# Decoder layer on eight cores: graph biases as columns times the identity, own mask and residual selected on TensorE

### What is the reference?

```python
x = layernorm(x + attention(x))                      # 16 heads of 16, causal
x = layernorm(x + vmap(per_graph)(ctx, x))           # x is the adjacency matrix here
x = layernorm(x + moe_ffn(x))                        # 16 experts of 176, top 4, and a shared one of 704

def gat_layer(x, adj, W, a_self, a_neigh, b):        # 8 heads of 32, called twice
    feat = einsum('nf,hfo->hno', x, W)
    attn_self = einsum('hno,ho->hn', feat, a_self)
    attn_neigh = einsum('hno,ho->hn', feat, a_neigh)
    e = leaky_relu(attn_self[:, :, None] + attn_neigh[:, None, :], 0.2)
    e = e + -1e10 * (1.0 - adj)[None]
    alpha = softmax(e, axis=-1)
    out = einsum('hnm,hmo->hno', alpha, feat) + b[:, None, :]
    return elu(out)                                  # heads side by side, [256, 256]
```

### What was edited?

The two graph bias rows are no longer transferred as rows, split into two parts and multiplied by a matrix of ones. Instead the bias is taken from a column of the graph weights already in SBUF, spread over 128 columns as the stationary operand, and multiplied by the identity, for each half of the 256 features. GpSimd makes two scaled identities, `idhalf[:, t, :]` = identity times `half[t]`. With them TensorE selects the core's own mask into PSUM bank 5, where VectorE reads it, and selects the core's own residual rows straight from `x1`; three VectorE operations that formed `x1own` and its mask are gone. The second folds are copied by two ScalarE operations in place of four. The warming products that wrote bank 5 write banks 0 and 4.

The list of semaphores changes with it (`bias_rows_loaded`, `bias_hi`, `bias_lo` go; `halves_ready`, `own_mask_ps` come).

```diff
--- before
+++ after
@@ -170,12 +170,13 @@
         x3 = spare[:, 0:2 * KD * P].rearrange("p (l k q) -> p l k q", l=2, k=KD)
+        idhalf = sb("idhalf", [P, NT, P])
         nshi = sb("nshi", [64, T], f32r)
...
         feat = sb("feat", [P, 2, NT, GH, GO])
-        mk = sb("mk", [P, NT + 1, T])
+        mk = sb("mk", [P, NT, T])
         gmin = sb("gmin", [P, UNITS + OWN_UNITS, 2])
@@ -270,11 +271,6 @@
-            sp.wait_ge(S["row_lo"], 2)
-            for i in range(NT):
-                sp.dma_start(rows_sb[:, i * D:(i + 1) * D].rearrange("o (k p) -> o k p", p=P),
-                             gatw[:, :, G_B + i:G_B + i + 1].rearrange("p k i -> i k p"),
-                             allow_slow_non_contiguous=True).then_inc(S["bias_rows_loaded"], 16)
             for half_of, cols in enumerate((slice(0, FH // 2), slice(FH // 2, FH))):
@@ -311,6 +307,9 @@
                                ALU.mult).then_inc(S["sel_ready"], 1)
+            for t in range(NT):
+                ins = pool.tensor_scalar(idhalf[:, t, :], ident, half[t], None, ALU.mult)
+            ins.then_inc(S["halves_ready"], 1)
@@ -452,9 +451,6 @@
             numerators(1)
-            act.wait_ge(S["bias_rows_loaded"], 32)
-            act.wait_ge(S["proj_ps"], NT)
-            act.activation(row2[0:1, :], rows_sb[:], ACT.Copy).then_inc(S["bias_hi"], 1)
             act.wait_ge(S["ns_ps"], 1)
@@ -477,12 +473,10 @@
                     act.wait_ge(S["fold1_ps"], 1)
-                    for f in range(KD):
-                        c0 = f * 2 * GH
-                        act.activation(fold1[:, f, :].rearrange("p (s c) -> p s c", s=2)[:, :, 0:GH],
-                                       PS[:, 6, c0:c0 + GH].unsqueeze(1).broadcast_to([P, 2, GH]), ACT.Copy)
-                        ins = act.activation(folds1[:, f, :], PS[:, 6, c0 + GH:c0 + 2 * GH], ACT.Copy)
-                    ins.then_inc(S["fold1_ready"], 1)
+                    both = PS[:, 6, 0:KD * 2 * GH].rearrange("p (f c) -> p f c", f=KD)
+                    act.activation(fold1[:, :, :].rearrange("p f (s c) -> p f s c", s=2)[:, :, :, 0:GH],
+                                   both[:, :, 0:GH].unsqueeze(2).broadcast_to([P, KD, 2, GH]), ACT.Copy)
+                    act.activation(folds1[:], both[:, :, GH:2 * GH], ACT.Copy).then_inc(S["fold1_ready"], 1)
                 if n == 7:
@@ -614,12 +608,16 @@
+            def bias_column(layer, k, target):
+
+                pe.matmul(target, gw[:, k, G_B + layer:G_B + layer + 1].broadcast_to([P, P]),
+                          ident.unsqueeze(1).broadcast_to([P, target.shape[1], P]), start=(k == 0), stop=False,
+                          skip_group_check=True)
+
             def graph_bias(layer, tiles, bank):
-                pe.wait_ge(S["bias_lo"], 1)
-                pe.matmul(PS[:, bank, 0:tiles * D].rearrange("p (t c) -> p t c", c=D), ones2[:],
-                          row2[:, layer * D:(layer + 1) * D].unsqueeze(1).broadcast_to([64, tiles, D]), start=True, stop=False,
-                          skip_group_check=True)
+                for k in range(KD):
+                    bias_column(layer, k, PS[:, bank, 0:tiles * D].rearrange("p (t c) -> p t c", c=D)[:, :, k * P:(k + 1) * P])
@@ -707,6 +705,15 @@
                 mm.then_inc(S["y_ready"], 1)
+
+            def own_mask():
+
+                pe.wait_ge(S["halves_ready"], 1)
+                pe.wait_ge(S["mask_ready"], 2)
+                for t in range(NT):
+                    mm = pe.matmul(PS[:, 5, D:2 * D], idhalf[:, t, :], mk[:, t, :], start=(t == 0), stop=(t == NT - 1),
+                                   skip_group_check=True)
+                mm.then_inc(S["own_mask_ps"], 1)
@@ -877,7 +884,8 @@
                 pe.wait_ge(S["feat_ready"], 1 + t)
-                pe.matmul(PS[:, 2, t * D:(t + 1) * D], ones2[:], row2[:, D:2 * D], start=True, stop=False, skip_group_check=True)
+                for k in range(KD):
+                    bias_column(1, k, PS[:, 2, t * D + k * P:t * D + (k + 1) * P].unsqueeze(1))
@@ -894,7 +902,7 @@
             turn_weights(5)
-            keep_warm(WARM_UNIT, 3)
+            own_mask()
             turn_weights(6)
@@ -906,7 +914,7 @@
             second_self(1)
-            keep_warm(WARM_SPLIT, 5)
+            keep_warm(WARM_SPLIT, 0)
             pe.wait_ge(S["ns_ready"], 2)
@@ -916,11 +924,11 @@
             spread(3, own_bank[3], 1)
-            keep_warm(WARM_SPREAD, 5)
+            keep_warm(WARM_SPREAD, 0)
             turn_weights(UNITS)
-            keep_warm(WARM_OWN, 5)
+            keep_warm(WARM_OWN, 4)
             turn_weights(UNITS + 1)
-            keep_warm(WARM_LAST_OWN, 5)
+            keep_warm(WARM_LAST_OWN, 4)
             turn_weights(UNITS + 2)
@@ -932,8 +940,9 @@
             for k in range(KD):
-                pe.matmul(PS[:, back_bank[k], 0:P], ident, x1own[:, 0, k * P:(k + 1) * P], start=True, stop=False,
-                          skip_group_check=True)
+                for t in range(NT):
+                    pe.matmul(PS[:, back_bank[k], 0:P], idhalf[:, t, :], x1[:, t, k * P:(k + 1) * P], start=(t == 0), stop=False,
+                              skip_group_check=True)
             keep_warm(WARM_BACK, 3)
@@ -1106,8 +1115,6 @@
             copy_sums(0, 0, 4)
-            dve.wait_ge(S["bias_hi"], 1)
-            dve.tensor_tensor(row2[32:33, :], rows_sb[:], row2[0:1, :].bitcast(f32), ALU.subtract).then_inc(S["bias_lo"], 1)
             divide_attended(0)
@@ -1125,10 +1132,10 @@
-            def mask_and_min(n, m):
+            def mask_and_min(n, mask):
                 for r in range(2):
                     a = al[:, n % UNITS, r, :]
-                    ins = dve.tensor_tensor_reduce(out=a, in0=a, in1=mk[:, m, :], scale=-1.0, scalar=3.4e38,
+                    ins = dve.tensor_tensor_reduce(out=a, in0=a, in1=mask, scale=-1.0, scalar=3.4e38,
                                                    op0=ALU.add, op1=ALU.min, accum_out=gmin[:, n, r:r + 1])
@@ -1200,7 +1207,7 @@
                 dve.wait_ge(S["z_leaky"], n % OWN_UNITS + 1)
-                mask_and_min(n, m)
+                mask_and_min(n, mk[:, m, :])
@@ -1224,9 +1231,6 @@
             reciprocals(1)
-            steps.link(dve.tensor_scalar(x1own[:, 0, :], x1[:, 0, :], half[0], None, ALU.mult))
-            steps.link(dve.scalar_tensor_tensor(x1own[:, 0, :], x1[:, 1, :], half[1], x1own[:, 0, :], ALU.mult, ALU.add))
-            own_mask = steps.mark(dve.tensor_scalar(mk[:, NT, :], x1own[:, 0, :], 1.0, MASK_SCALE, ALU.subtract, ALU.mult))
             negative(1, 5)
@@ -1238,10 +1242,10 @@
             low_weights(WHOLE, 0)
-            steps.wait(own_mask)
+            dve.wait_ge(S["own_mask_ps"], 1)
             for n in range(UNITS, UNITS + OWN_UNITS):
                 dve.wait_ge(S["z_leaky"], n + 1 - UNITS + OWN_UNITS)
-                mask_and_min(n, NT)
+                mask_and_min(n, PS[:, 5, D:2 * D])
                 if n == UNITS + 2:
```

More of the change, by code:

```diff
@@ L199, in decoder_layer @@
         y = o_sb[:, 0, :]
-        names = """ones_ready half_ready fill_ready onehot_ready x0_loaded x1_loaded xres_ready bias_loaded wqk0_loaded wqk1_loaded wv_loaded rows_loaded row_hi row_lo bias_rows_loaded bias_hi bias_lo consts_loaded
+        names = """ones_ready half_ready fill_ready onehot_ready x0_loaded x1_loaded xres_ready bias_loaded wqk0_loaded wqk1_loaded wv_loaded rows_loaded row_hi row_lo consts_loaded
             mask_loaded xres_loaded fold_w_loaded gat_w_loaded ctx_loaded wo_loaded ffn_w0_loaded ffn_w1_loaded down_w_loaded
@@ L205, in decoder_layer @@
             sums_copied sums_ps on_ready oT_ps oT_ready0 oT_ready1 y_ready var_ready rstd_ready std_ready mask_ready own_ready
-            fold_ps fold_ready fold1_ps fold1_ready ns_ps self0_ps ns_ready grec_ready gsum_ps recip_ready gT_ready gT_ps feat_ps feat_ready z_ready z_leaky self_ps own_grec own_gsum own_rec own_pv own_gneg own_gexp v_masked
+            fold_ps fold_ready fold1_ps fold1_ready ns_ps self0_ps ns_ready grec_ready gsum_ps recip_ready gT_ready gT_ps feat_ps feat_ready z_ready z_leaky halves_ready own_mask_ps self_ps own_grec own_gsum own_rec own_pv own_gneg own_gexp v_masked
             alpha_ready aT_ps aT_dve aT_act last_aT_dve gpv_done gneg_ready gexp_ready ghT_ready
```

### Where does the old version spend its time?

The page is one execution under the profiler, slowest core; times in us unless marked ns, Lnnn a source line. Parts: engine busy times, 40 slices in busy tenths (PEclk is TensorE's granted clock), DMA queues, the critical chain, the costliest instruction groups (busy, mean ns, idle before and its releaser), DMA issues.

```text
span 112.0 us, 2074 instructions; the slowest of 8 cores (111.1 to 112.0 us)
## 1 busy us (share of the span) xinstructions
PE 103.9 (93%) x769; PEld 76.0 (68%) x773; DVE 75.1 (67%) x205; ACT 64.4 (58%) x156; POOL 15.5 (14%) x29
## 2 busy tenths in 40 slices
PE   7999999999999899799899999999999999999950
PEld 2343676777776658466775475666999999999830
DVE  2202999756944798999668876489997597752222
ACT  3330464575785999996659941389665367016210
POOL 7000293037530202000000001020000000000000
PEclk9999999999999999999999999999999999999999
DMA  2999669999999989960000000000000000000001
GB/s 48 206 260 278 202 146 395 267 269 320 314 325 352 337 315 331 293 225 20 6 0 0 0 0 0 0 0 3 6 0 0 0 0 0 6 0 0 0 0 47
DMA packets 4095, 13.92 MB, mean 124 GB/s; under 512 B 821, under 2 KB 2229, under 8 KB 3958
## 3 DMA queue, kind: packets, MB, share of 16 engines
q1 hardware_dynamic: 3798, 13.27, 38.7%
q10 hardware_dynamic: 288, 0.52, 2.1%
HBM read 13.66 MB, written 0.13 MB: 123 GB/s over the span
## 4 chain that ended last, share of the span: by engine, by line
PE 61%; DVE 22%; ACT 11%; issue 3%; POOL 0%; DVEq 0%; ACTq 0%
PE PS L966 13%; PE PS L982 11%; PE PS L558 6%; ACT work L400 5%; PE PS L717 3%; PE PS L975 3%; ACT work L391 3%; PE PS L567 2%; DVE work L1020 2%; PE PS L672 2%; DVE negm L1052 2%; PE PS L707 2%; PE PS L655 2%; PE PS L603 1%; PE PS L680 1%
## 5 line engine op out<-in xcount | busy, mean ns | idle before, releaser
L966 PE MATMUL PS<-w,spare 128*128 128x352 f32 x96 | 18.4, 338 | 0.2 <-DVE w L1088 0.2
L966 PEld LDWEIGHTS PS<-w,spare 128*128 128x128 f32 x96 | 15.7, 189 | 0.8 <-issue 0.4
L558 PE MATMUL PS<-const-bfloat16-1.0 128*128 128x512 bf16 x41 | 13.6, 463 | 0.9 <-PEq L1426 0.8
L982 PE MATMUL PS<-probs,work 128*128 128x256 f32 (+1 forms) x56 | 13.3, 381 | 0.0
L400 ACT ACTIVATE work<-work,gmin 128x256 f32<-128x256 f32 x24 | 12.0, 511 | 0.2
L982 PEld LDWEIGHTS PS<-probs,work 128*128 128x128 f32 (+1 forms) x56 | 10.2, 190 | 1.4 <-issue 0.3
L1318 DVE SCALAR_TENSOR_TENSOR qk<-gy,comb,PS 128x176 f32<-128x176 f32 x20 | 7.0, 392 | 5.9 <-PE PS L966 5.9
L391 ACT ACTIVATE work<-PS,self 128x256 f32<-128x256 f32 x24 | 9.2, 493 | 2.5 <-PE PS L634 2.5
L1131 DVE CUSTOM_DVE_ANT_0 work<-work,mk 128x256 f32<-128x256 f32 x24 | 9.0, 419 | 1.4 <-ACT work L391 1.4
L558 PEld LDWEIGHTS PS<-const-bfloat16-1.0 128*128 128x128 bf16 x45 | 4.9, 114 | 6.6 <-issue 4.7
L538 ACT ACTIVATE gy<-PS 128x352 f32<-128x352 f32 x10 | 4.6, 462 | 7.8 <-PE PS L966 7.8
(11 more groups left out here) (198 smaller groups left out, 191.1 us busy)
## 6 DMA issues: line engine op xcount, KB each, us to landing
probs<-in_wdown SPq DMA_DIRECT2D x1, 3584.0 KB, 15.2
wg_sb<-in_wgate SPq DMA_DIRECT2D x2, 1760.0 KB, 14.7
wu_sb<-in_wup SPq DMA_DIRECT2D x2, 1760.0 KB, 19.6
wqkv_sb<-in_wqkv ACTq DMA_DIRECT2D x2, 256.0 KB, 4.4
gw<-in_gatw SPq DMA_DIRECT2D x1, 371.0 KB, 6.8
xT_sb<-in_xT SPq DMA_DIRECT2D x2, 128.0 KB, 4.4
wqkv_sb<-in_wqkv SPq DMA_DIRECT2D x1, 256.0 KB, 6.3
x<-in_bvo SPq DMA_DIRECT2D x1, 256.0 KB, 7.0
```

Source lines behind the costliest of these rows:

```text
L558: pe.matmul(PS[:, bank, 0:cols], warm[:, 0:P], warm[:, 0:cols], start=True, stop=True, skip_group_check=True)
L966: mm = pe.matmul(PS[:, bank + c % 2, 0:CH], a, b, start=(n == 0), stop=(n == len(terms) - 1))
L982: mm = pe.matmul(PS[:, 4, 0:D], hidT[0:n, i, :], wd_sb[0:n, i, :], start=False, stop=(i == NHT - 1), skip_group_check=True)
```

### What were the times without the change?

| | us |
|---|---|
| median of 3 timed runs, slowest core | 113.67 |
| lowest and highest of them | 113.59, 114.02 |
| the profiled execution: span of the slowest core (core 6) | 112.0 |
| spans of the eight cores in it | 111.1 to 112.0 |
| TensorE busy (matmuls) | 103.9 (93%) |
| VectorE busy | 75.1 (67%) |
| ScalarE busy | 64.4 (58%) |
| GpSimd busy | 15.5 (14%) |
| chain that ended last, by engine | PE 61%, DVE 22%, ACT 11%, issue 3% |

### Did it help?

New time over old: 1.0137, so slower.

| | before | changed |
|---|---|---|
| median of the timed runs, slowest core | 113.68 us (4 runs) | 115.27 us (4 runs) |
| lowest and highest | 113.59, 114.02 | 115.16, 115.48 |
| ratio of the two, 95% interval | | 1.0137 [1.0122, 1.0152] |
| span of the slowest core in the profiled execution | 112.0 us | 113.4 us |
| TensorE busy | 103.9 us, 769 instructions | 106.2 us, 789 |

The changed kernel is slower by 1.37%, about 1.6 us. Every engine but TensorE and GpSimd has less to do, and still the time is longer. By the program TensorE has 16 matmul instructions more, and the profile's weight loads say the same (773 before, 789 after); the 769 matmuls of before lack four warming products, of which 41 have a record and 45 a weight load. The granted clock of TensorE was 1.00 on every core of both kernels in each stretch up to 95 us, which is the upper of its two levels, 2.4 GHz.

The account below looks back on a forecast made before the run. The chain of waits between 40 and 70 us was taken to run through TensorE again and again; 0.6 + 0.5 + 0.3 + 0.6 - 0.1 = +1.9 us gave 115.5 us, between 114.4 and 116.4 us.

Parts of the forecast that it names:

- First graph bias: TensorE, ahead of VectorE's copy: four 256-column instructions (0.95 us) replace L620's 512-column product (0.34 us), nothing absorbs it: +0.6 us.
- Own mask: Before the transpose at 49.86 us: four 256-column instructions take 0.95 us where 0.45 us were free: +0.5 us.
- Second bias, first tile: On the chain at L880: four 128-column instructions take 0.64 us where L880 took 0.31 us: +0.3 us.
- The second tile's bias: Second bias on the second tile: has slack under ScalarE, no cost counted.
- Residual: L935 doubles from four to eight instructions, ahead of the last graph products and on the chain: +0.6 us.
- Removed work: Bias-row operations, two small fold copies, three VectorE operations near 52 us, where VectorE only waited: 0.1 us gain.
- The strongest way to the other side: Bias rows' packets and waits hold back attention and expert weights, VectorE's freed work shortens own units: near 113.0 us; faster 6%.

### Why was the prediction right in direction and within its range, and where one of its terms missed?

The main cause is shown: the change gave TensorE 17 matmul instructions more and one warming product less, most of them in places where the chain of waits ran through TensorE, while what it took away came from engines that were waiting. With the biases alone changed the kernel took 114.80 us against 113.84, with the own mask alone 114.22 and with the residual alone 114.01; by the chains these are +0.96, +0.34 and +0.16 us, and their sum of 1.46 us is the whole change's 1.47 us from the output projection to the layer norm behind the residual. The timed loss was 1.6 us, 1.37% with an interval of 1.22 to 1.52%. The ratios of the three single changes (0.78, 0.27 and 0.08%) add up to 1.13%; each is known to within 0.2 to 0.3%, so they agree with the whole without showing that nothing is left over, and it is the chains that close the sum.

The forecast was 115.5 us, from a sum of +1.9 us; measured were 115.27 us and +1.6 us.

- First graph bias, forecast +0.6 us. Measured +0.63 us. The forecast took 0.95 us for the new products and 0.34 us for the one removed, from one start to the next, and so measured they hold TensorE 0.96 us (40.74 to 41.70) and 0.34 us (40.89 to 41.23). Their neighbours nearly cancel: the output projection ahead holds it 0.10 us less than before, and the feature products behind 0.11 us more. The chain cuts the same time otherwise: 0.86 us for the new products, 0.42 us for the one removed, and 1.06 us in place of 0.86 us for the features. Why 0.20 us moved from one row to the next stands below.
- Own mask, forecast +0.5 us. Measured +0.35 us. From the end of ScalarE's exponentials to the weighed features it is 1.07 us (50.38 to 51.45) where it was 0.71 us (49.81 to 50.52). From start to start, as the forecast counted, the mask holds TensorE 0.87 us (49.98 to 50.85) and not 0.95 us, which is 0.42 us past the 0.45 us that were free; the transposes behind it, whose data are ready by then, hold it 0.53 us (50.85 to 51.38) where they held it 0.59 us (49.86 to 50.45). The mechanism held: with the own mask moved ahead by two groups of transposes, into a wait of TensorE, the loss fell by 0.4 us and the chain had no trace of it.
- Second bias, first tile, forecast +0.3 us. Measured +0.33 us. The second tile's bias had slack, as forecast: from ScalarE's leaky ReLU at 59.01 us on, the delay stays at 1.26 us.
- Residual, forecast +0.6 us "ahead of the last graph products and on the chain". Measured +0.16 us, in the whole change and alone. This is the mis-sized term, for two reasons. The forecast doubled the whole 0.64 us of the four instructions, but eight take 1.09 us, +0.45 us: some 0.2 us of the 0.64 us is paid once, at the first of them (see below on products of another form). And before, the last graph product had waited for VectorE's last ELU operation, so its weights could be loaded no earlier than at 68.09 us, and it took 0.50 us; now TensorE comes later than VectorE, the load runs ahead, and the pieces behind the warming products shrink from 1.10 to 0.81 us (67.85 to 68.95, 69.56 to 70.37). With the residual alone changed and the two warming products behind it left out, TensorE was early again, and the distance from the residual to the layer norm was 2.19 us, against 2.18 us before. 0.45 less 0.29 is 0.16 us. That the row stood on the chain said that TensorE was the last there, not by how much.
- Removed work, forecast 0.1 us of gain. Measured none. VectorE's idle time ahead of the second tile's weighed features rose from 0.85 to 2.64 us. ScalarE's two larger fold copies take less time than the four (0.16 us against 0.24 us from the first start to the next exponential, 44.90 to 45.06 and 44.41 to 44.65), and ScalarE then waits 0.31 us for VectorE.
- The strongest way to the other side, that the bias rows' transfers and the freed VectorE work were worth more than the chain shows, did not happen. The changed kernel issues 3579 packets where there were 4095, and arrives at the output projection at 39.78 us and not 39.83.

The rule of the Trainium skill, PSUM — Partial Sum Buffer, section "Engine vs sequencer instructions", that matmuls start and complete in program order, agrees with the trace for the starts: the transposes behind the own mask began at 50.85 us, behind the last of the mask's four instructions (50.6 us), although their data were there at 50.38 us. The Trainium skill's FP8 and Floating Point Precision, section "TensorE Precision Notes", says that true FP32 makes four passes through the array. By that, at one column per clock, the two bias products of 256 columns would take 2 x 4 x 256 / 2.4 GHz = 0.853 us, an estimate from that page; the chain has 0.86 us. One column per clock is what the warming products of this trace show: nine of 512 columns, back to back from 68.42 us on before the change, start 0.22 us apart, and 512 / 2.4 GHz is 0.213 us.

The feature products take 0.20 us longer behind the bias column, but by the timelines this time was there before and has only moved. They use 64 rows of the array (`64*128` in the rows), the old bias product with the matrix of ones did too, and the output projection and the bias column use 128. Where products of another form follow, their first weight load begins with them and not ahead of them. Before, that was the old bias product: its load begins at 40.89 us, as it does itself, after 0.33 us without a load, and the features' load then runs 0.23 us ahead of them. Of the 0.42 us that this product of 512 columns took on the chain, 0.22 us is what 512 columns take in a stream, and 0.20 us is left. After, it is the features: their load begins at 41.70 us, as they do, after the same 0.33 us, while the bias column's load runs ahead. In the traces of both kernels this holds at all of the 118 places where a group of products of another form could be matched with its load, 88 of them without a wait for another engine: the load leads by no more than 0.03 us. Behind products of the same form, and without such a wait, it led by more in 87 of 110 places. With the bias moved away, so that the projection's 128-row products come before the features, these take as long again (1.06 us, 41.25 to 42.31). So the change from 128 to 64 rows costs the chain some 0.2 us, and both kernels pay it once between the projection and the features. This is read from the traces; a run that changes the number of rows alone was not tried. First come the weight loads of before, then the products and a weight load of the changed kernel:

```profile
40.89 0.18 PEld L620 LDWEIGHTS PS<-row,ones 64*128 64x128 f32 x1 [0.33 <-issue]
41.00 0.85 PEld L627 LDWEIGHTS PS<-cw 64*128 64x128 f32 x4
```

```profile
40.74 1.03 PE L613 MATMUL PS<-con,gw 128*128 128x256 f32 x4
41.70 1.13 PE L625 MATMUL PS<-cw 64*128 64x256 f32 x4
```

```profile
41.70 0.73 PEld L625 LDWEIGHTS PS<-cw 64*128 64x128 f32 x4 [0.33 <-issue]
```

### What carries over to other kernels?

Taking work from engines that wait and giving it to the engine that the chain runs through makes a kernel slower, even where it saves transfers, copies and 1.9 us of VectorE's busy time. If such work has to be there, its place in the program decides its price: the same four instructions cost 0.35 us ahead of a transpose that was ready, and by the chain nothing in a place shortly before, where the engine waited. A row on the chain says that its engine came last, not that each added 0.1 us counts in full: look for what would be waited for next, and for a weight load that a wait has laid open. And a row's length is not that of its instructions alone: where the form of the products changes, some 0.2 us are paid once, so four instructions of 128 columns took 0.64 us and eight of them 1.09 us.

### What did the runs show of the hardware that was not expected?

- A product that waits on another engine has its weight load behind the wait as well: the same two instructions of 128 columns took 0.22 us when released early and 0.50 us when they and their load waited for VectorE. How much of the 0.28 us is the load was not separated; the first record of the pair that waited is 0.38 us long where the others are 0.27 us.
- VectorE's masking of 128x256 elements takes 0.42 us with the mask in PSUM as with the mask in SBUF, its data in SBUF in both cases.
- The float32 products of 64 rows took 1.06 us for four instructions of 256 columns behind products of 128 rows, and 0.86 us behind a product of 64 rows. Wherever products followed those of another form (118 places in the two traces), their weight load led them by no more than 0.03 us.
